# Cross-attention and linear-attention kernel: in the last two period boundaries, attention products ahead of the last down block, and attention's rows and the first up block ahead of elu's transposes

### What is the reference?

```python
qn = _layer_norm(Q, ln_q_g, ln_q_b)
q, k, v = heads(qn @ Wq + bq), heads(KV @ Wk + bk), heads(KV @ Wv + bv)
attn = softmax(q @ k.T / sqrt(DH))
x = Q + (merge(attn @ v) @ Wo + bo)
h = _layer_norm(x, ln_ff_g, ln_ff_b)
x = x + silu(h @ W1 + b1) @ W2 + b2
# second layer, key = value = KV
Q_phi, K_phi = elu(x), elu(KV)
state = K_phi.T @ KV
Z = 1.0 / (Q_phi @ K_phi.sum(0) + ATTN_EPS)
x = x + (Q_phi @ state) * Z
out = layer_norm(x) * gamma + beta
```

### What was edited?

It touches the order of instructions alone. "g is None" with a batch a holds in periods 31 and 32: there `down(3)` now comes behind the last two transposed scores and the four attention products. "f is None" with a batch b holds in periods 32 and 33: there TensorE does attention's row transposes and the first up block ahead of elu's transposes, ScalarE copies the attention products ahead of elu's exponential and does the first gate directly behind that exponential, and VectorE does `attention_out` ahead of the split of elu's columns.

```diff
@@ TensorE, period
+                if f is None and b is not None:
+                    attention_rows(b)
+                    up(0)
                 if e is not None:
                     q_phi_columns(e, a)
-                if b is not None:
+                if f is not None and b is not None:
                     attention_rows(b)
                 if f is not None:
                     project_kv(f, a, b)
                 if e is not None:
                     linear_attention(e, b)
-                up(0)
+                if f is not None or b is None:
+                    up(0)
                 if b is not None:
                     attention_columns(b, f, d, e)
...
                 if a is not None:
                     scores_T(a, b, 4)
                     scores_T(a, b, 5)
-                down(3)
+                if g is not None or a is None:
+                    down(3)
                 if a is not None:
                     scores_T(a, b, 6)
                     scores_T(a, b, 7)
                     for G in range(H // 4):
                         attend(a, b, f, G)
+                    if g is None:
+                        down(3)
@@ ScalarE, period
+                def copies():
+                    wait(act, aug_ps, number(b))
+                    copy_attention(0)
+                    copy_attention(1)
+
+                if f is None and b is not None:
+                    copies()
                 if e is not None:
                     act.wait_ge(x2_mined, done(e))
                     nc.scalar.activation(q_phi[:], q_phi[:], ACT.Exp).then_inc(x2_exped, 1)
-                if b is not None:
-                    wait(act, aug_ps, number(b))
-                    copy_attention(0)
-                    copy_attention(1)
+                if f is not None and b is not None:
+                    copies()
+                if f is None and b is not None and not is_last(d):
+                    gate(0)
...
-                if not is_last(d):
+                if not is_last(d) and (f is not None or b is None):
                     gate(0)
@@ VectorE, period
                     hidden(d, 1)
+                if f is None and b is not None:
+                    attention_out(b)
                 if e is not None:
                     dve.wait_ge(qpT_hid, done(e))
                     lo_part(qpT_lo[:], bank(1), qpT_hi[:]).then_inc(qpT_split, 1)
-                if b is not None:
+                if f is not None and b is not None:
                     attention_out(b)
```

### What does the profiler show before the change?

How to read it: one execution, slowest core, us unless ns; L and a number is a source line. 1 busy time by engine, 2 the same in 40 slices (tenths; PEclk the granted TensorE clock), 3 DMA queues, 4 the chain that set the end, 5 groups by cost and what they waited for, 6 DMA issues and landing times.

```text
span 926.0 us, 21786 instructions
## 1 busy us (share of the span) xinstructions
PE 892.5 (96%) x7640; PEld 818.4 (88%) x7640; DVE 671.4 (73%) x1543; ACT 578.1 (62%) x1259; POOL 560.6 (61%) x911
## 2 busy tenths in 40 slices
PE   6879999999999999999999999999999999999996
PEld 3558999999999999999999999999999999998885
DVE  4666777777777777777777777777777777777755
ACT  3546667666666766666676666666666666666542
POOL 5234356765665676565567656566765656676556
PEclk9789999999999999999999999999999999999998
DMA  7333344442344444234444423444442244443000
GB/s 212 62 61 58 57 81 80 76 63 59 59 68 81 81 76 64 59 57 69 80 81 76 66 59 56 69 80 82 75 67 60 55 69 80 81 76 52 15 13 34
DMA packets 56675, 63.69 MB, mean 69 GB/s; under 512 B 8051, under 2 KB 44021, under 8 KB 56566
## 3 DMA queue, kind: packets, MB, share of 16 engines
q1 hardware_dynamic: 56134, 61.51, 37.8%
q10 hardware_dynamic: 432, 0.79, 0.6%
HBM read 15.87 MB, written 8.39 MB: 26 GB/s over the span
## 4 chain that ended last, share of the span: by engine, by line
PE 91%; DVE 4%; DMA 2%; ACT 1%; issue 1%; SPq 1%; POOL 1%; POOLq 0%; DVEq 0%; ACTq 0%
PE X L536 19%; PE X L442 18%; PE X L328 17%; PE S L552 6%; PE S L458 6%; PE X L568 6%; PE X L366 5%; PE S L328 5%; PE S L404 3%; PE S L366 2%; PE X L382 1%; DMA k_stack<-k_hi 1%; PE S L491 1%; PE X L478 1%; DVE neg_max L944 1%
## 5 line engine op out<-in xcount | busy, mean ns | idle before, releaser
L1247 POOL TENSOR_TENSOR a_lo<-act_f,a_hi 128x512 fp32r<-128x512 f32 x128 | 163.8, 1292 | 177.5 <-ACT a_hi L699 177.5
L835 ACT ACTIVATE probs_all<-S 120x512 f32<-120x512 f32 x256 | 135.2, 602 | 30.6 <-PE S L552 30.6
L442 PE MATMUL X<-hT_lo,w_hi 128*128 128x256 f32 x512 | 148.2, 290 | 0.0
L705 ACT ACTIVATE late<-X 128x512 f32<-128x512 f32 x128 | 75.8, 592 | 112.7 <-PE X L442 112.7
L536 PE MATMUL X<-w_lo,a_hi 128*128 128x256 f32 x512 | 145.3, 284 | 0.0
L442 PE MATMUL X<-hT_hi,w_lo 128*128 128x256 f32 x512 | 143.0, 279 | 0.0
L442 PE MATMUL X<-hT_hi,w_hi 128*128 128x256 f32 x512 | 142.8, 279 | 0.0
L536 PE MATMUL X<-w_hi,a_hi 128*128 128x256 f32 x512 | 142.4, 278 | 0.0
L536 PE MATMUL X<-w_hi,a_lo 128*128 128x256 f32 x512 | 142.4, 278 | 0.0
L944 DVE TENSOR_REDUCE neg_max<-S 128x8 f32<-128x960 f32 x128 | 141.0, 1144 | 0.2 <-PE S L458 0.2
L952 DVE SCALAR_TENSOR_TENSOR act_f<-late,X 128x512 f32<-128x512 f32 x128 | 86.9, 679 | 36.4 <-ACT late L705 36.2
(11 more groups left out here) (169 smaller groups left out, 2415.1 us busy)
## 6 DMA issues: line engine op xcount, KB each, us to landing
q_stack<-q_hi SPq DMA_DIRECT2D x62, 256.0 KB, 5.6
xs<-in_x_dram SPq DMA_DIRECT2D x32, 256.0 KB, 2.7
q_stack<-q_lo SPq DMA_DIRECT2D x31, 256.0 KB, 7.0
out_dram<-x_tiles SPq DMA_DIRECT2D x31, 256.0 KB, 2.1
k_stack<-k_hi SPq DMA_DIRECT2D x128, 60.0 KB, 4.2
cs<-in_ctx_dram SPq DMA_DIRECT2D x32, 120.0 KB, 2.1
k_stack<-k_lo SPq DMA_DIRECT2D x64, 60.0 KB, 4.0
act_f<-in_L_xattn_W_dram SPq DMA_DIRECT2D x1, 1024.0 KB, 7.7
```

Source lines behind the costliest of these rows:

```text
L442: last = nc.tensor.matmul(o, (w1_hi, w1_lo)[s][:, c, m * P:(m + 1) * P], (hT_hi, hT_lo)[v][:, c], start=(n == 0), stop=(n == len(parts) - 1))
L705: nc.scalar.activation(th[:, u % 2], X[:, 2 + u % 2], ACT.Tanh, scale=0.5).then_inc(th_set, 1)
L835: nc.scalar.activation(probs[:, 2 * p:2 * p + 2], S[0:LK, p % 4].rearrange("k (h q) -> k h q", h=2), ACT.Exp).then_inc(probs_set, 1)
L1247: G.tensor_tensor(a_lo[:, u], act_f[:, u], a_hi[:, u].bitcast(F32), ALU.subtract).then_inc(a_split, 1)
```

### How fast was the old version?

| quantity | value |
|---|---|
| median of 3 runs | 928.52 us (928.42 to 929.69) |
| profiled execution | 927.86 us, span 926.0 us |
| TensorE (PE) busy | 892.5 us, 96% of the span |
| VectorE (DVE) busy | 671.4 us, 73% |
| ScalarE (ACT) busy | 578.1 us, 62% |
| GpSimd (POOL) busy | 560.6 us, 61% |
| the chain that ended last, by engine | PE 91%, DVE 4%, DMA 2%, ACT 1% |

### What was predicted before the run?

TensorE was taken to bound the last periods. Losing 0.9 to 1.1 us at each of two boundaries, plus 0.2 to 0.4 us from later VectorE work, gave about 2.2 us: 930.7 us expected, between 929.4 and 931.9.

### Faster or slower?

About level: a run takes 0.46% more time than it did.

The changed kernel took 933.05 us (median of 5 runs, 930.98 to 933.90) against 928.52 us of the kernel before (5 runs): ratio 1.0046, 95% interval 1.0031 to 1.0061. It is slower, by about 4.5 us, which is twice the forecast of 2.2 us and outside its range. The profiled execution took 932.95 us, span 931.1 us. The number of instructions is the same. TensorE's busy time grew by 3.0 us (892.5 to 895.5) of the 5.1 us by which the span grew, so the loss is partly slower products and partly idle time; VectorE's stayed as it was (671.4 and 670.9 us).

A forecast was written before the change was run, and what follows sets the result against it.

The forecast's parts named there:

- the direction and its reason: Whole kernel: slower, chance 0.60, because no work is removed and elu starts later with less work left to cover the waits.
- TensorE would wait 1.0 us for elu and 1.4 us for the split of elu's columns, 2.4 us in place of 1.5 at each boundary: Period boundaries: row transposes and first up block cover elu only partly, nothing covers copy and split; 0.9 to 1.1 us lost each.
- Elu would start some 2.3 us later: Period boundary: 2.49 us of score and attention products ahead of the down block delay elu, which would end near 856.5.
- 0.2 us would come on top because the attention products wait for the last exponentials: Attention products at each boundary: now waiting for the last exponentials, they add perhaps 0.2 us of idle time.
- 0.2 to 0.4 us over both boundaries from VectorE's later maxima: Stretch following the boundaries: VectorE's residual, split and maxima come later against TensorE and may add 0.2 to 0.4 us.
- The sum of 2.2 us: Whole kernel: losses at two boundaries plus VectorE's later work in the following stretch, about 2.2 us in all.
- No term for TensorE's clock: TensorE at the boundaries: the prediction lists idle time and later VectorE work, and gives no size for any clock change.
- The rival in which the moved work hides elu entirely and the kernel gains 3 us: Both boundaries: transposes and up block hide the elu chain, later slack takes the rest, near 925.5 us; chance of faster 0.09.

### Why was the prediction right in direction and wrong in size?

The main cause of the measured slowdown is the order itself: it puts the last down block behind the attention products, and elu, which needs that block's result, starts later. In the traces of the kernel before, of the whole change and of the down block moved alone, the linear attention starts 5.4 us after the end of this down block at the first boundary. The change ends the down block 2.75 us later there; the first up block, done meanwhile, gives back 1.42 us, and about 1.3 us are lost. With the down block moved alone the kernel took 934.75 us, 6.2 us more than before (1.0068); with the rows and the up block moved alone 930.55 us, 2.0 us more (1.0021); with both, 933.05 us beside 928.52 us, and 931.97 us beside 928.53 us in a second comparison. Between fixed points around the two boundaries the order costs about 3.1 us: that is what the whole change measured there with its idle time filled by unused products, in a trace in which the granted clock stayed at 1.00 (3.14 us, and 931.59 us in all, 3.1 more than the 928.53 us beside it). A fall of the granted clock at one boundary added about 1.1 us in each of the two traces of the change.

The prediction had the direction and its reason right. Two steps failed: the price of the order was put at 2.2 us and measured about 3.1, and the clock, which cost about 1.1 us more in the traces, was put at nothing without a reason. With 3.1 us alone the kernel would take about 931.7 us (an estimate, 928.52 plus 3.14), still inside the stated range.

Point by point; the terms ahead of the clock's are read at boundaries at which the granted clock did not fall:

- *TensorE would wait 1.0 us for elu and 1.4 us for the split of elu's columns, 2.4 us in place of 1.5 at each boundary.* Right: 1.02 and 1.40 us at the first boundary, against 0.99 and 0.53 before, +0.90 us; 0.86 and 1.40 at the second, against 1.00 and 0.53, +0.73 us. The split's wait carries it, as forecast.
- *Elu would start some 2.3 us later, and perhaps 0.2 us would come on top because the attention products wait for the last exponentials.* The 0.2 us were right: the attention products took 2.15 us in one piece against 1.93, and TensorE's weight loads among them stood idle 0.49 us until ScalarE had written the last exponentials. What was missing is the down block, which took 1.59 us behind the attention products against 1.40 before; what in the new place slows it was not tested. From the products of the linear state to the end of the same work ahead of the boundary passed 7.68 us (845.52 to 853.20) against 7.24 before (846.00 to 853.24): +0.44 us, and +0.46 us at the second boundary (9.73 against 9.27). The start of elu moved by 2.75 us, not 2.3.
- *0.2 to 0.4 us over both boundaries from VectorE's later maxima.* Too small. From the end of the linear attention and the first up block to the next transposes of the second normalisation passed 11.59 us (860.29 to 871.88) against 11.09 (859.43 to 870.52): +0.50 us at the first boundary alone, 0.35 of it a wait of the second half of the scores for the maxima. At the second boundary it was 0.12 us (8.57 against 8.45).
- *The sum of 2.2 us.* The terms of the first boundary, 0.44, 0.90 and 0.50, make 1.84 us, those of the second, 0.46, 0.73 and 0.12, about 1.3. That is about 3.1 us, which the filled kernel confirms by itself (3.14 us). The forecast's own terms, with the 0.2 us of the exponentials at both boundaries, reach from 2.0 to 2.6 us; what it had too small beyond that is the down block (0.4 us) and the maxima (0.62 in place of 0.2 to 0.4).
- *No term for TensorE's clock.* This step failed outright. In one trace of the change the granted clock fell to 0.50 at the first boundary, and the stretch around it was 1.11 us longer than in the trace in which it held there (27.47 against 26.36 us), with the same two waits of 1.02 and 1.40 us ahead of it. In the other trace it fell at the second boundary, 1.17 us (26.38 against 25.21). At half the clock the linear attention took up to 2.80 us in place of 1.72. Part of the loss came back: at the first boundary TensorE, later itself, no longer waited 0.35 us for VectorE's maxima. Order and clock together are the 4.27 and 4.33 us by which the two traces are longer in these stretches; the timed differences are 4.5 and 3.4 us.
- *The rival in which the moved work hides elu entirely and the kernel gains 3 us.* Without the moved down block, elu's wait did vanish, but the rows then waited 0.71 us for the copy of the attention products and the split's wait was 1.45 us, so even this part alone lost 2.0 us.

What stays open: how often the clock falls in executions that were not traced, and with it why the same changed kernel took 933.05 us in one comparison and 931.97 us in the other. Filling the idle time lowered the median only from 931.97 to 931.59 us, which the intervals (1.0022 to 1.0048, 1.0024 to 1.0050) don't tell apart. That idle time brings the fall is suggested by where it fell, and not shown.

### What carries over to other kernels?

Work that covers one wait is usually taken from another: before moving it, write down for both waits what runs beneath them before and after. Here the chain from the last down block over elu to the linear attention had a nearly fixed length, 5.2 to 5.4 us at either boundary in every trace in which TensorE waited for elu and nothing filled the wait, so what starts this chain later delays everything behind it. Where a change leaves TensorE idle stretches close together, allow for products at half the clock behind them: it came at one of two boundaries in each trace of the change and cost about 1.1 us, half as much as the whole forecast.

### What did the runs show of the hardware that was not expected?

- Two idle stretches of 1.02 and 1.40 us, with four transposes between them, came ahead of a fall of the granted clock to 0.50 (1.2 of 2.4 GHz); no single idle stretch there was longer than 1.40 us. The same two stretches at the same boundary in another execution were followed by no fall, and neither were 0.71 and 1.45 us with the rows and the up block moved alone, nor 0.99 and 0.53 us in the trace of the kernel before.
- With the last down block moved alone, a single idle stretch of 3.29 us came ahead of a fall to 0.51 at the first boundary, and 3.15 us at the second were followed by none.
- The whole change had the fall at the first boundary in one execution and at the second in another, and in neither at both. The Trainium skill, "TensorE: Matmul & The Clock Gate", section "What's actually happening", says that the activity watch behind the gate runs freely and does not start anew with a kernel; a fall that changes its place from one execution to the next agrees with it.
- With both idle stretches of the first boundary filled by unused products down to 0.32 and 0.21 us, and those of the second to 0.17 and 0.22 us, the granted clock stayed at 1.00 at both boundaries of the one traced execution.
